# Feed-forward weight preparation: transposing DMAs issued from SyncE, the steps of a chunk regrouped, a second sign buffer

## The chip, the cores and the metric

The kernel runs on the eight cores of one Trainium2 chip. Each core takes a quarter of one of the two sequences (2048 tokens of 8192) in two rounds of 1024 tokens. All cores run the same program, and no core waits for another. The metric is the device time of the slowest core, in microseconds.

## What is computed

One transformer layer: layer norm, sliding-window attention with a two-step output projection, a residual, a second layer norm, and a feed-forward part with weights that are quantized to -1, 0 and 1. Only the last of these matters here:

```python
def _quantize(w):
    gamma = jnp.mean(jnp.abs(w))
    return jnp.clip(jnp.round(w / (gamma + EPS)), -1.0, 1.0)

def _bitlinear(x, w):
    return jnp.matmul(x, _quantize(w).T)

x1 = _bitlinear(x, w1)          # w1: 5632 x 2048
x2 = _bitlinear(x, w2)          # w2: 5632 x 2048
hidden = jax.nn.sigmoid(x1) * x2
return _bitlinear(hidden, w3)   # w3: 2048 x 5632
```

## The kernel before

The program is a list of operations for each engine, written in one order by `Builder.op`. Each engine takes its own operations strictly in the order in which the Python code emits them. An operation names the tokens that it waits for; the wait stands in the queue of the engine that issues the operation. That holds for DMAs too: a DMA whose wait isn't over holds up everything behind it on the queue of the engine that issues it.

After a first pass over the weights that computes the three means, each round runs the phases a to g. Phases a to f are layer norm, the projections, attention, the output projection and the second layer norm. Phase g (`ph_g`) is the feed-forward part, and it is the one that the change touches. It handles the 5632 hidden features in 44 chunks (NW) of 128, grouped in windows of 6 (SG), the last window having 2. The loop over the chunks of a window emits, for chunk c:

1. x1 of chunk c: 32 matmuls (L1220), which wait for the transposed w1 of the chunk.
2. `prep(c + 1)`: the loads, the quantization and the transposes of w1, w2 and w3 for the next chunk.
3. The sigmoid of x1 of chunk c on ScalarE (L1235).
4. x2 of chunk c in two halves of 16 matmuls (L1245), both into the same PSUM columns. After each half VectorE multiplies it with the sigmoid into the hidden tile (L1256). The second half waits until the first has been read.

When the chunks of a window are done, x3 is computed for the 8 token tiles: 192 matmuls (L1275), which VectorE adds to the residual in 16 operations of 1024 columns (L1290).

`prep` calls `prep_w12` for w1, `prep_w12` for w2 and `prep_w3` for w3. Each of these works in two halves of 1024 columns. In the kernel before a half is emitted as a whole, then the next:

- a load of 512 KB from SyncE into one of two staging slots (L1135 for w1 and w2, L1167 for w3). It waits until the slot's last reader is done.
- the quantization, in `quant_half`. For w1 and w3 ScalarE takes two signs (L1112 into the buffer `O_S1`, L1117 into a slot of `O_QD`), and VectorE adds them (L1120). For w2 VectorE does all of it in three operations (L1097, L1103, L1107). `O_QD` has two slots; the slot is taken again only when the transpose that read it has landed (`sq_free`).
- a transposing DMA from SBUF to SBUF, issued from ScalarE (L1147 for w1 and w2, L1182 for w3). It waits for the quantized half and, in the first half, for the matmuls that last read the destination.

The one buffer `O_S1` means that L1112 of a half waits for L1120 of the half before it (`self._s1_rd`).

Of the kernel before, what the change touches and what calls it, by code (L numbers as in the profile page):

```python
# [11 lines left out]
AF = mybir.ActivationFunctionType  # L12
# [35 lines left out]
O_W1T, O_W2T, O_FST, O_SGM, O_S1, O_QD, O_HID = (  # L48
    0, 4096, 8192, 12288, 14336, 16384, 18432)
O_S1B = 15360  # L50
NQD = 2


class Builder:
# [1018 lines left out]
    def ph_g(self, r):  # L1073
        P = self
        nwin = (NW + SG - 1) // SG
        stg_free = [None, None]
        sq_free = [None, None, None]
        self._s1_rd = None
        self._s1b_rd = None
        self._qd_n = 0  # L1080
        w1t_free = [None, None]
        w2t_free = [None, None]
        w3_free = [self.T_LN2] * 7
# [11 lines left out]
        def quant_half(src_off, wsel, dst, t_ld, extra=()):  # L1095
            if wsel == 1:
                ta = P.op("vector", lambda e: e.tensor_scalar(  # L1097
                    out=P.bf(O_S1B, 1024), in0=P.f32(src_off, 1024),
                    scalar1=P.invg[:, 1:2], scalar2=0.5,
                    op0=ALU.mult, op1=ALU.is_ge),  # L1100
                    waits=[t_ld, self.T_GAMMA] + list(extra) +
                    [self._s1b_rd])
                tb = P.op("vector", lambda e, dst=dst: e.tensor_scalar(  # L1103
                    out=dst, in0=P.f32(src_off, 1024),
                    scalar1=P.invg[:, 3:4], scalar2=0.5,
                    op0=ALU.mult, op1=ALU.is_ge), waits=[ta])
                tc = P.op("vector", lambda e, dst=dst: e.tensor_tensor(  # L1107
                    out=dst, in0=P.bf(O_S1B, 1024), in1=dst,
                    op=ALU.subtract), waits=[tb])
                self._s1b_rd = tc  # L1110
                return tc, tb
            t1 = P.op("scalar", lambda e: e.activation(  # L1112
                out=P.bf(O_S1, 1024), in_=P.f32(src_off, 1024), func=AF.Sign,
                bias=P.b_m05[:], scale=P.invg[:, wsel:wsel + 1]),
                waits=[t_ld, self.T_GAMMA, self.t_consts] + list(extra) +
                [self._s1_rd])
            t2 = P.op("scalar", lambda e, dst=dst: e.activation(  # L1117
                out=dst, in_=P.f32(src_off, 1024), func=AF.Sign,
                bias=P.b_p05[:], scale=P.invg[:, wsel:wsel + 1]), waits=[t1])
            t3 = P.op("vector", lambda e, dst=dst: e.tensor_tensor(  # L1120
                out=dst, in0=P.bf(O_S1, 1024), in1=dst,
                op=ALU.add), waits=[t2])
            self._s1_rd = t3
            return t3, t2


        def prep_w12(c, wsel, fw_in, dst_base, free_list, war):
            sl = c % 2
            dst = dst_base + sl * 2048
            toks = []  # L1130
            for hf in range(2):
                ssl = self.gst % 2
                self.gst += 1
                t_ld = P.op("sync", lambda e, c=c, hf=hf, ssl=ssl,
                            fw_in=fw_in: e.dma_start(  # L1135
                                out=P.f32(O_FST + ssl * 2048, 1024),
                                in_=fw_in[c * 128:(c + 1) * 128,
                                          hf * 1024:(hf + 1) * 1024]),
                            dma=f"dF{ssl}", waits=[stg_free[ssl], war])
                qsl = self._qd_n % NQD  # L1140
                self._qd_n += 1
                t_q, t_sf = quant_half(O_FST + ssl * 2048, wsel,
                                       P.bf(O_QD + qsl * 1024, 1024), t_ld,
                                       extra=[sq_free[qsl]])
                stg_free[ssl] = t_sf
                t_tr = P.op("scalar", lambda e, dst=dst, hf=hf, qsl=qsl:
                            e.dma_start(  # L1147
                                out=P.bf(dst + hf * 1024, 1024)
                                .rearrange("p (cc q) -> p cc q", q=128),
                                in_=P.bf(O_QD + qsl * 1024, 1024)  # L1150
                                .rearrange("p (cc q) -> p cc q", q=128),
                                transpose=True),
                            dma=f"dT{qsl}",
                            waits=[t_q, free_list[sl] if hf == 0 else None])
                sq_free[qsl] = t_tr
                toks.append(t_tr)
            return dst, toks

        def prep_w3(c, war):
            sl = c % 7  # L1160
            dst = O_W3A + sl * 2048
            toks = []
            for hf in range(2):
                ssl = self.gst % 2
                self.gst += 1
                t_ld = P.op("sync", lambda e, c=c, hf=hf, ssl=ssl:
                            e.dma_start(  # L1167
                                out=P.f32(O_FST + ssl * 2048, 1024)
                                .rearrange("p (m q) -> p m q", q=128),
                                in_=P.fw3_in  # L1170
                                .rearrange("(m p) (cc q) -> p m cc q",
                                           p=128, q=128)
                                [:, hf * 8:(hf + 1) * 8, c, :]),
                            dma=f"dF{ssl}", waits=[stg_free[ssl], war])
                qsl = self._qd_n % NQD
                self._qd_n += 1
                t_q, t_sf = quant_half(O_FST + ssl * 2048, 2,
                                       P.bf(O_QD + qsl * 1024, 1024), t_ld,
                                       extra=[sq_free[qsl]])
                stg_free[ssl] = t_sf  # L1180
                t_tr = P.op("scalar", lambda e, dst=dst, hf=hf, qsl=qsl:
                            e.dma_start(  # L1182
                                out=P.bf(dst + hf * 1024, 1024)
                                .rearrange("p (m q) -> p m q", q=128),
                                in_=P.bf(O_QD + qsl * 1024, 1024)
                                .rearrange("p (m q) -> p m q", q=128),
                                transpose=True),
                            dma=f"dT{qsl}",
                            waits=[t_q, w3_free[sl] if hf == 0 else None])
                sq_free[qsl] = t_tr  # L1190
                toks.append(t_tr)
            return dst, toks
# [12 lines left out]
        for win in range(nwin):  # L1205
# [4 lines left out]
            for cw in range(ncw):  # L1210
# [6 lines left out]
                for kc in range(NKC):  # L1217
                    for nn in range(2):
# [8 lines left out]
                                    waits=[tk1[0], tk1[1], self.T_LN2,  # L1227
                                           x1ps_rd[cpar], self.T_E,
                                           out_guard[0] if cpar else None]
# [3 lines left out]
                if c + 1 < NW:  # L1233
                    prep(c + 1)
                t_sg = P.op("scalar", lambda e, x1ps=x1ps: e.activation(  # L1235
                    out=P.f32(O_SGM, 1024), in_=x1ps,
                    func=AF.Sigmoid, scale=0.5),
                    waits=[t_x1, hid_rd[cw], self.T_LN2, x2ps_rd])
                x1ps_rd[cpar] = t_sg
                t_hd = None  # L1240
                for nn in range(2):
                    t_x2 = None
                    for kc in range(NKC):
# [8 lines left out]
                                    waits=[tk2[0], tk2[1], x2ps_rd]  # L1252
                                    if kc == 0 else [],
# [3 lines left out]
                                    out=P.bf(O_HID + cw * 1024 + nn * 512,  # L1257
                                             512),
                                    in0=P.f32(O_SGM + nn * 1024, 512),
                                    in1=P.P1[:, 1024:1536], op=ALU.mult),  # L1260
                                waits=[t_x2, t_sg] + ([hid_rd[cw]]
                                                      if nn == 0 else []))
# [4 lines left out]
            for j in range(NT):  # L1267
                for dh in range(2):
                    pco = dh * 1024
                    t_m = None  # L1270
                    for half in range(2):
                        for cw in range(ncw):
# [9 lines left out]
                                waits=[hid_t[cw], w3tk[cw][0], w3tk[cw][1],  # L1282
                                       out_ev[(j, dh)],
                                       out_ev[((j - 1) % NT, dh)]]
                                if (cw == 0 and half == 0) else
                                ([hid_t[cw], w3tk[cw][0], w3tk[cw][1]]
                                 if cw == 0 else [w3tk[cw][0], w3tk[cw][1]]),
# [3 lines left out]
                                   out=P.f32(O_X + j * 4096 + dh * 2048,  # L1291
                                             1024),
                                   in0=P.P0[:, pco:pco + 1024], scalar=0.5,
                                   in1=P.f32(O_X + j * 4096 + dh * 2048,
                                             1024),
                                   op0=ALU.mult, op1=ALU.add),
                               waits=[t_m, out_ev[(j, dh)]])
# [7 lines left out]
            if win == nwin - 1:  # L1305
                for j in range(NT):
# [5 lines left out]
                                         in_=P.f32(O_X + j * 4096, 2048)),  # L1312
                                     dma=f"dST{j}",
                                     waits=[out_ev[(j, 0)], out_ev[(j, 1)]])
# [109 lines left out]
```

How the kernel before makes its waits and increments, by code:

```python
                    def body(eng):  # L101
                        hi = {}
                        for waits, fn, incs in self.ops[ename]:
                            for (n, v) in waits:
                                if hi.get(n, 0) >= v:
                                    continue
                                eng.wait_ge(self.semh[n], v)
                                hi[n] = v
                            ins = fn(eng)
                            for (n, k) in incs:
                                ins.then_inc(self.semh[n], k)
```

## Time and profile before

| | us |
|---|---|
| median of 2 timed runs | 8142.4 (8140.54 to 8144.25) |
| the profiled execution | 8028.61 |
| its span on the slowest core, core 7 | 8027.1 |
| spans of the eight cores | 7988.1 to 8027.1 |

Names in the rows: PE is TensorE's matmuls, PEld its weight loads, DVE is VectorE, ACT is ScalarE, POOL is GpSimd. A q behind an engine's name (ACTq, SPq) means its instruction queue: the issue of a DMA, or a wait in the queue. `arena` is the one SBUF tensor in which all the buffers named above lie, so an SBUF-to-SBUF transpose is arena<-arena and a weight load arena<-ffn_w. Times in a timeline count from the start of the span. The feed-forward part of round 0 lies at 2534 to 4301 us, that of round 1 from 6255 us to the end.

### The profile page before, as it was taken

Reading aid. Unit: us, or ns where it says so; the run is one execution under the profiler, and the core shown is the slowest. Engines: PE = TensorE matmul, PEld = TensorE weight load, DVE = VectorE, ACT = ScalarE, POOL = GpSimd, SP = SyncE. Lnnn points to the kernel's source line nnn. Section 1 sums busy time; section 2 is a strip of 40 time slices with the busy share of each in tenths; the row PEclk is TensorE's granted clock in tenths of the full one; section 3 lists DMA queues with packets and bytes.
Section 4 is the critical chain, followed back from the end, with each engine's and each line's share of the span. In section 5 each row is a group of like instructions: output and inputs, shape, how many; then the busy total and the mean of one; then the engine's idle time right before and its main releaser. Section 6 shows DMA issues by size and latency. Waiting matters only on the chain.

```text
span 8027.1 us, 59615 instructions; the slowest of 8 cores (7988.1 to 8027.1 us)
## 1 busy us (share of the span) xinstructions
PE 4433.9 (55%) x20148; PEld 1989.8 (25%) x20148; DVE 2459.5 (31%) x4159; ACT 1662.5 (21%) x2088; POOL 104.3 (1%) x149
## 2 busy tenths in 40 slices
PE   0003447748884555556653436776887355655666
PEld 0002113323332222222221212332333122222222
DVE  4553353311113222232323254331112223322333
ACT  0003112211003232222222111221002322223221
POOL 0000000000000000000000000000000000000000
PEclk9998655559996777777776555557998677777878
DMA  7771100023342565555554100003442555556554
GB/s 227 255 237 54 20 2 4 3 63 63 58 67 61 115 140 119 116 115 115 115 128 126 28 6 3 3 3 84 67 71 37 122 117 115 114 125 135 114 113 120
DMA packets 927034, 718.78 MB, mean 90 GB/s; under 512 B 597984, under 2 KB 851952, under 8 KB 904208
## 3 DMA queue, kind: packets, MB, share of 16 engines
q1 hardware_dynamic: 278224, 477.44, 19.9%
q10 hardware_dynamic: 559104, 138.81, 11.9%
q0 software_dynamic: 89408, 98.71, 7.9%
q8 instruction: 167, 2.74, 0.1%
q14 instruction: 131, 1.07, 0.0%
HBM read 657.89 MB, written 16.78 MB: 84 GB/s over the span
## 4 chain that ended last, share of the span: by engine, by line
PE 43%; DVE 16%; DMA 16%; ACT 13%; issue 6%; ACTq 6%; DVEq 1%; POOL 0%; SPq 0%; POOLq 0%
PE P L1011 11%; PE P L1275 7%; PE P L1245 6%; DMA arena<-arena 6%; DMA arena<-ffn_w 5%; ACT arena L1117 4%; ACT arena L1112 4%; DVE arena L1120 3%; PE P L969 3%; DMA arena<-out_w 3%; ACTq L1182 3%; ACTq L1147 3%; PE PT L375 2%; PE P L762 2%; PE P L772 2%
## 5 line engine op out<-in xcount | busy, mean ns | idle before, releaser
L1245 PE MATMUL P<-arena 128*128 128x512 bf16 x2816 | 821.0, 457 | 1468.5 <-DVE arena L1256 1468.5
L1112 ACT ACTIVATE arena<-arena,b_m,invg 128x1024 bf16<-128x1024 f32 x352 | 435.6, 1237 | 2271.7 <-issue 1787.9
L1011 PE MATMUL P<-arena 128*128 128x512 bf16 x4096 | 885.3, 379 | 7.0 <-ACT arena L985 7.0
L1245 PEld LDWEIGHTS P<-arena 128*128 128x128 bf16 x2816 | 313.5, 114 | 1961.7 <-issue 1756.4
L1220 PE MATMUL P<-arena 128*128 128x512 bf16 x2816 | 624.9, 380 | 28.0 <-DMA arena<-arena 28.0
L1275 PE MATMUL P<-arena 128*128 128x512 bf16 x2816 | 614.9, 379 | 6.9 <-DVE arena L1290 5.4
L1120 DVE TENSOR_TENSOR arena<-arena 128x1024 bf16<-128x1024 bf16 x352 | 243.0, 690 | 1125.0 <-ACT arena L1117 1125.0
L1022 DVE TENSOR_TENSOR arena<-arena,P 128x512 f32<-128x512 f32 x256 | 176.2, 688 | 1224.7 <-PE P L1011 1224.7
L375 PE MATMUL PT<-idn,arena 128*128 128x128 bf16 x1152 | 145.5, 306 | 695.6 <-DVE arena L690 269.8
L1011 PEld LDWEIGHTS P<-arena 128*128 128x128 bf16 x4096 | 400.2, 98 | 492.2 <-issue 10.8
L1117 ACT ACTIVATE arena<-arena,b_p,invg 128x1024 bf16<-128x1024 f32 x352 | 436.4, 1240 | 33.4 <-ACT arena L1112 0.8
L1290 DVE SCALAR_TENSOR_TENSOR arena<-P,arena 128x1024 f32<-128x1024 f32 x256 | 312.1, 1224 | 315.7 <-PE P L1275 313.7
L969 PE MATMUL P<-arena 128*128 128x512 bf16 x1024 | 239.9, 399 | 260.0 <-DMA arena<-out_w 260.0
L1220 PEld LDWEIGHTS P<-arena 128*128 128x128 bf16 x2816 | 276.0, 98 | 362.4 <-issue 32.2
L985 ACT ACTIVATE arena<-P 128x512 bf16<-128x512 f32 x256 | 152.8, 597 | 1015.6 <-PE P L969 1015.6
L789 ACT ACTIVATE arena<-P 128x640 bf16<-128x640 f32 x256 | 180.2, 704 | 866.2 <-PE P L784 866.1
L1275 PEld LDWEIGHTS P<-arena 128*128 128x128 bf16 x2816 | 273.5, 98 | 345.6 <-issue 19.9
L1256 DVE TENSOR_TENSOR arena<-arena,P 128x512 bf16<-128x512 f32 x176 | 121.0, 688 | 766.3 <-PE P L1245 544.6
L314 PE MATMUL P<-ones_cf,red 128*1 128x1 f32 x6 | 0.6, 163 | 589.6 <-DVE red L311 589.6
L762 PE MATMUL P<-arena 128*128 128x128 bf16 x1024 | 150.6, 301 | 290.2 <-DVE arena L833 251.3
L288 DVE TENSOR_REDUCE gacc<-arena 128x1 f32<-128x2048 f32 x104 | 237.7, 2286 | 228.7 <-DMA arena<-ffn_w 228.6
L375 PEld LDWEIGHTS PT<-idn,arena 128*128 128x128 bf16 x1152 | 111.3, 137 | 734.0 <-issue 734.0
(126 smaller groups left out, 3958.6 us busy)
## 6 DMA issues: line engine op xcount, KB each, us to landing
arena<-ffn_w SPq DMA_DIRECT2D x528, 512.0 KB, 4.2
arena<-ffn_w SPq DMA_DIRECT2D x120, 1024.0 KB, 6.0
arena<-out_w POOLq DMA_DIRECT2D x64, 1024.0 KB, 12.4
arena<-h SPq DMA_DIRECT2D x40, 1024.0 KB, 6.1
arena<-out_w POOLq DMA_DIRECT2D x8, 2048.0 KB, 24.6
out<-arena SPq DMA_DIRECT2D x16, 1024.0 KB, 5.6
arena<-ffn_w SPq DMA_DIRECT2D x16, 768.0 KB, 4.3
arena<-arena ACTq DMA_TRANSPOSE x528, 4.5
```

What stands on the lines that cost most here:

```text
L375: lambda e, c=c: e.transpose(P.PT[:, c * 128:(c + 1) * 128], src_fn(c), P.iden[:]),
L762: e.matmul(psB[:, c * 128:(c + 1) * 128], P.bf(O_KT + (j + c) * 128, 128), P.bf(O_QTN + (j * H + hh) * 128, 128), start=(c == 0), stop=False),
L969: kc=kc, pco=pco: e.matmul(P.P1[:, pco:pco + 512], P.bf(O_W1G + kc * 2048 + oc * 128, 128), P.bf(O_ATT + (g * 4 + kc) * 1024 + th * 512, 512),
L1011: e.matmul(P.P0[:, (j % 4) * 512: (j % 4) * 512 + 512], P.bf(O_Y1 + kc2 * 1024 + j * 128, 128), P.bf(O_W2QS[s3] + (kc2 % 8) * 512, 512), s ...
L1112: t1 = P.op("scalar", lambda e: e.activation(out=P.bf(O_S1, 1024), in_=P.f32(src_off, 1024), func=AF.Sign, bias=P.b_m05[:], scale=P.invg[: ...
L1117: t2 = P.op("scalar", lambda e, dst=dst: e.activation(out=dst, in_=P.f32(src_off, 1024), func=AF.Sign, bias=P.b_p05[:], scale=P.invg[:, ws ...
L1120: t3 = P.op("vector", lambda e, dst=dst: e.tensor_tensor(out=dst, in0=P.bf(O_S1, 1024), in1=dst, op=ALU.add), waits=[t2])
L1147: e.dma_start(out=P.bf(dst + hf * 1024, 1024) .rearrange("p (cc q) -> p cc q", q=128), in_=P.bf(O_QD + qsl * 1024, 1024) .rearrange("p (cc ...
L1220: x1ps=x1ps: e.matmul(x1ps[:, nn * 512:(nn + 1) * 512], P.bf(d1 + kc * 128, 128), P.bf(O_LN2T + kc * 1024 + nn * 512, 512), start=(kc == 0 ...
L1245: e.matmul(P.P1[:, 1024:1536], P.bf(d2 + kc * 128, 128), P.bf(O_LN2T + kc * 1024 + nn * 512, 512), start=(kc == 0), stop=(kc == NKC - 1)),
L1275: pco=pco, dh=dh, half=half, ncw=ncw: e.matmul(P.P0[:, pco + half * 512: pco + half * 512 + 512], P.bf(O_HID + cw * 1024 + j * 128, 128), ...
L1290: e.scalar_tensor_tensor(out=P.f32(O_X + j * 4096 + dh * 2048, 1024), in0=P.P0[:, pco:pco + 1024], scalar=0.5, in1=P.f32(O_X + j * 4096 + ...
```

## The change

Four edits, all in phase g:

- The transposing DMAs are issued from the queue of SyncE and no longer from that of ScalarE.
- In `prep_w12` and `prep_w3` the steps are regrouped: first both loads, then both quantizations, then both transposes, where it was load, quantization, transpose for each half.
- The first sign of a half goes alternately into `O_S1` and a new buffer `O_S1C`, so that L1112 waits for the sum of two halves ago.
- `O_S1C` takes the last 1024 columns of the arena, behind the w3 slots.

Sizes, numbers of operations and what each computes stay as they were. The core of the diff (`prep_w3` is changed as `prep_w12` is):

```diff
 O_S1B = 15360
+O_S1C = 88064
@@ quant_half
-            t1 = P.op("scalar", lambda e: e.activation(
-                out=P.bf(O_S1, 1024), in_=P.f32(src_off, 1024), func=AF.Sign,
+            pp = self._s1_ping
+            self._s1_ping ^= 1
+            s1o = O_S1 if pp == 0 else O_S1C
+            t1 = P.op("scalar", lambda e, s1o=s1o: e.activation(
+                out=P.bf(s1o, 1024), in_=P.f32(src_off, 1024), func=AF.Sign,
...
-                [self._s1_rd])
+                [self._s1_rd[pp]])
...
-            self._s1_rd = t3
+            self._s1_rd[pp] = t3
@@ prep_w12
-            toks = []
+            lds, qts, qsls = [], [], []
             for hf in range(2):
                 ssl = self.gst % 2
                 self.gst += 1
                 t_ld = P.op("sync", ...,
                             dma=f"dF{ssl}", waits=[stg_free[ssl], war])
+                lds.append((t_ld, ssl))
+            for hf in range(2):
+                t_ld, ssl = lds[hf]
                 qsl = self._qd_n % NQD
                 self._qd_n += 1
+                qsls.append(qsl)
                 t_q, t_sf = quant_half(O_FST + ssl * 2048, wsel,
                                        P.bf(O_QD + qsl * 1024, 1024), t_ld,
                                        extra=[sq_free[qsl]])
                 stg_free[ssl] = t_sf
-                t_tr = P.op("scalar", lambda e, dst=dst, hf=hf, qsl=qsl:
+                qts.append(t_q)
+            toks = []
+            for hf in range(2):
+                qsl = qsls[hf]
+                t_tr = P.op("sync", lambda e, dst=dst, hf=hf, qsl=qsl:
                             e.dma_start(..., transpose=True),
                             dma=f"dT{qsl}",
-                            waits=[t_q, free_list[sl] if hf == 0 else None])
+                            waits=[qts[hf], free_list[sl] if hf == 0
+                                   else None])
                 sq_free[qsl] = t_tr
```

## Rows read from the trace of the kernel before

**Rows 1.** The page, part 1: busy time of each engine, share of the span.
```profile
PE 4433.9 (55%) x20148; PEld 1989.8 (25%) x20148; DVE 2459.5 (31%) x4159; ACT 1662.5 (21%) x2088; POOL 104.3 (1%) x149
```

**Rows 2.** Waits, 3000 to 3500 us: who waited for whom, total, times, longest.
```profile
ACT arena L1112 <- issue: 252.8, 28, 48.4
...
PE P L1245 <- DVE arena L1256: 200.7, 12, 18.1
...
DVE arena L1097 <- DMA arena<-arena: 34.8, 12, 4.5
```

**Rows 3.** Timeline of one chunk: start us, us, engine, line, operation [idle before].
```profile
3110.74 1.24 ACT L1112 ACTIVATE arena<-arena,b_m,invg 128x1024 bf16<-128x1024 f32 x1 [7.28 <-issue]
3112.07 1.24 ACT L1117 ACTIVATE arena<-arena,b_p,invg 128x1024 bf16<-128x1024 f32 x1
...
3114.18 8.99 ACTq L1147 DMA_TRANSPOSE arena<-arena  x3
...
3119.45 0.75 DVE L1097 TENSOR_SCALAR arena<-arena,invg 128x1024 bf16<-128x1024 f32 x1 [3.02 <-DMA arena<-arena]
...
3123.32 1.24 ACT L1112 ACTIVATE arena<-arena,b_m,invg 128x1024 bf16<-128x1024 f32 x1 [10.02 <-issue]
...
3131.60 1.23 ACTq L1182 DMA_TRANSPOSE arena<-arena  x1
3132.94 1.02 ACT L1235 ACTIVATE arena<-P 128x1024 f32<-128x1024 f32 x1 [2.21 <-issue]
...
3141.52 0.69 DVE L1256 TENSOR_TENSOR arena<-arena,P 128x512 bf16<-128x512 f32 x1 [6.77 <-PE P L1245]
```

**Rows 4.** The sigmoid's line in the feed-forward part of round 0: count, first and last start.
```profile
L1235 ACT ACTIVATE arena<-P x44: 1023/1023/1025, 2590.4 to 4272.7; 128x1024 f32<-128x1024 f32 x44
```

**Rows 5.** The chain across a window's end: start us, us, what.
```profile
3231.70 1.03 ACT arena L1235
...
3282.05 1.23 ACTq L1147
...
3305.40 1.03 ACT arena L1235
```

**Rows 6.** Timeline of the last two chunks of round 1, for which nothing is prepared.
```profile
7978.73 1.02 ACT L1235 ACTIVATE arena<-P 128x1024 f32<-128x1024 f32 x1 [2.21 <-issue]
7993.14 1.02 ACT L1235 ACTIVATE arena<-P 128x1024 f32<-128x1024 f32 x1 [13.38 <-PE P L1220]
```

**Rows 7.** Waits of SyncE's queue, 3000 to 3500 us.
```profile
SPq L107 <- ACT arena L1117: 366.0, 48, 50.6
SPq L107 <- DVE arena L1103: 82.0, 24, 6.4
```

**Rows 8.** L1135, all loads of w1 and w2: issue in ns, then issue to landing.
```profile
L1135 SPq DMA_DIRECT2D arena<-ffn_w x352: 327/328/433, 2452.0 to 7959.0; - x176
...
DMA to landing us min/median/max: 3.5/4.1/5.3
```

**Rows 9.** L1135, two loads issued 0.4 us apart at 2452 us.
```profile
DMA to landing us min/median/max: 3.7/4.1/4.6
```

**Rows 10.** The transpose issued at 3080.36 in the timeline; landing of the one at 3109.3.
```profile
3080.36 9.83 ACTq L1147 DMA_TRANSPOSE arena<-arena  x3
...
DMA to landing us min/median/max: 3.1/3.1/3.1
```

**Rows 11.** L1167, a load of w3 from 3081.9 us; then one from 3088.2 us.
```profile
DMA to landing us min/median/max: 6.1/6.1/6.1
...
DMA to landing us min/median/max: 4.1/4.1/4.1
```

**Rows 12.** Timeline at the start of the feed-forward part of round 0.
```profile
2534.26 1.23 ACT L1112 ACTIVATE arena<-arena,b_m,invg 128x1024 bf16<-128x1024 f32 x1
...
2590.35 1.02 ACT L1235 ACTIVATE arena<-P 128x1024 f32<-128x1024 f32 x1
```

More of the change, by code:

```diff
@@ L1077, in ph_g @@
         sq_free = [None, None, None]
-        self._s1_rd = None
+        self._s1_rd = [None, None]
         self._s1b_rd = None
+        self._s1_ping = 0
         self._qd_n = 0
@@ L1119, in quant_half @@
                 bias=P.b_p05[:], scale=P.invg[:, wsel:wsel + 1]), waits=[t1])
-            t3 = P.op("vector", lambda e, dst=dst: e.tensor_tensor(
-                out=dst, in0=P.bf(O_S1, 1024), in1=dst,
+            t3 = P.op("vector", lambda e, dst=dst, s1o=s1o: e.tensor_tensor(
+                out=dst, in0=P.bf(s1o, 1024), in1=dst,
                 op=ALU.add), waits=[t2])
-            self._s1_rd = t3
+            self._s1_rd[pp] = t3
             return t3, t2
@@ L1161, in prep_w3 @@
             dst = O_W3A + sl * 2048
-            toks = []
+            lds, qts, qsls = [], [], []
             for hf in range(2):
@@ L1174, in prep_w3 @@
                             dma=f"dF{ssl}", waits=[stg_free[ssl], war])
+                lds.append((t_ld, ssl))
+            for hf in range(2):
+                t_ld, ssl = lds[hf]
                 qsl = self._qd_n % NQD
                 self._qd_n += 1
+                qsls.append(qsl)
                 t_q, t_sf = quant_half(O_FST + ssl * 2048, 2,
@@ L1180, in prep_w3 @@
                 stg_free[ssl] = t_sf
-                t_tr = P.op("scalar", lambda e, dst=dst, hf=hf, qsl=qsl:
+                qts.append(t_q)
+            toks = []
+            for hf in range(2):
+                qsl = qsls[hf]
+                t_tr = P.op("sync", lambda e, dst=dst, hf=hf, qsl=qsl:
                             e.dma_start(
@@ L1188, in prep_w3 @@
                             dma=f"dT{qsl}",
-                            waits=[t_q, w3_free[sl] if hf == 0 else None])
+                            waits=[qts[hf], w3_free[sl] if hf == 0
+                                   else None])
                 sq_free[qsl] = t_tr
```

## The prediction, made before the changed kernel ran

> **What bounds the kernel now.** The page's part 1 comes first, and it names no bound: TensorE is at work 55% of the span and no other engine over 31% [rows 1]. So the question is which queue of waits sets the pace of the stretch that the change touches. The waits of one stretch of the feed-forward part show it. TensorE stands for 200.7 us of 500 before L1245, 12 times, always for L1256, the product with the sigmoid; ScalarE stands 252.8 us before L1112 for "issue", which is a transposing DMA in its own queue that waits [rows 2].
>
> The timeline shows why [rows 3]. ScalarE's order for a chunk is: the quantization and six transposes of the next chunk, then the sigmoid of this one. Each transpose waits in ScalarE's queue for VectorE, and issuing it takes 1.23 us. The sigmoid at 3132.94 us starts only when the last transpose (3131.60) is issued. Behind the sigmoid come L1256, the second half of x2 and L1256 again (3141.52), and only then VectorE adds the signs for the next transpose. It is one loop through ScalarE's queue, VectorE and TensorE's second half.
>
> Its period: 44 sigmoids start between 2590.4 and 4272.7 us, so 43 gaps make 1682.3 us [rows 4]. Seven of them hold a window's end, each 3305.40 - 3231.70 = 73.7 us [rows 5]. One is the last, with nothing to prepare, 7993.14 - 7978.73 = 14.4 us [rows 6]. The other 35 take (1682.3 - 7 x 73.7 - 14.4)/35 = **32.9 us**.
>
> Loads are not in this loop. SyncE's queue waits for L1117 or L1103, the last readers of a staging slot, for 448 of 500 us [rows 7]: each load is issued as soon as a slot is free, a whole half ahead, and flies while the other half is quantized. Among the waits of the stretch none is for a weight load; L1097 of w2 and, after 10.02 us, L1112 of w3 [rows 3] wait for the slot of a transpose that hasn't landed or hasn't been issued.
>
> **The change, part by part.**
>
> *Transposes off ScalarE's queue; signs in pairs; second buffer.* ScalarE now takes the four signs of w1 in a row, and later the four of w3. Starts of two signs are 3112.07 - 3110.74 = 1.33 us apart. From the last sign's start to the transpose's issue, with VectorE's sum between, it is 3114.18 - 3112.07 = 2.11 us [rows 3]. So a matrix of w1 or w3 takes 3 x 1.33 + 2.11 = 6.10 us from its first sign to the issue of its second transpose. For w2, a half takes from L1097 at 3119.45 to its transpose, which ends the group of three at 3114.18 + 8.99 and takes 1.23, so starts at 3121.94: 2.48 us, and 4.96 for two.
>
> *Transposes into SyncE's queue, ahead of the next loads.* This is where the cost is. SyncE's order becomes: two loads of w1, two transposes of w1, two loads of w2, two transposes, two of w3, two transposes, and so on. The second transpose of a matrix waits for its quantized half, and both loads of the next matrix stand behind it. Their staging slots have been free for long, but the load can't be issued. So three times in a chunk nothing of the next matrix is on its way when the last is done, and the whole load is exposed. (The same holds for the transposes' own waits on the destination: the matmuls that they wait for are a chunk or a window old, and cost nothing.)
>
> What is exposed each time, from the start of the second transpose: its issue, to the next instruction 3132.94 - 3131.60 = 1.34 us [rows 3]; the load from issue to landing; and 0.10 us from landing to the first sign, an estimate from the usual step between engines (L1117 of 3112.07 ends at 3113.31; 2.11 - 1.24 = 0.87 us to the transpose holds a sum of 0.69 us and two such steps). Issuing a transpose on SyncE isn't seen before; I take ScalarE's 1.23, not the 0.33 of a load [rows 8], since it is the same transfer.
>
> The load's latency is the uncertain term. Its median is 4.1 us for w1 and w2 [rows 8]. Of two loads issued together the first lands after 3.7 us, the second after 4.6 [rows 9]: 512 KB ahead on the same queue cost 0.9 us. Ahead of our load now runs a transpose of 256 KB, issued 1.34 us before, which alone lands after 3.1 us [rows 10]. I take 0.5 us for it: 4.6 us for w1 and w2. For w3, a load with no transpose just ahead landed after 4.1 us; with one issued 1.5 us ahead (3080.36 against 3081.9), after 6.1 us [rows 10, 11]. I take 4.9. The bounds for all: below 3.7 and 4.1, above 6.1.
>
> Of the two queues the Trainium skill (DMA: Bandwidth & Descriptors, "Issuing engines are not separate DMA queues") says that transfers of all issuing engines share the same DMA engines, so that moving an issue saves only the sequencer's time. By that alone the sum would be 6 x 1.23 = 7.4 us less per chunk on ScalarE, 25.5 us. The 6.1 us of rows 11, on a queue of its own, agree about the sharing; but the rule leaves out what stands behind the waiting instruction.
>
> The new loop, from second transpose to second transpose:
> - w1: 1.34 + 4.6 + 0.10 + 6.10 = 12.14
> - w2: 1.34 + 4.6 + 0.10 + 4.96 = 11.00
> - w3: 1.34 + 4.9 + 0.10 + 6.10 = 12.44
>
> Together **35.6 us** per chunk, against 32.9. It is a loop of SyncE's queue and the quantization; the sigmoid is no longer in it. The sigmoid, L1256, half of x2 and L1256 take 3141.52 + 0.69 - 3132.94 = 9.3 us [rows 3] from the last sign of w3. VectorE is wanted for the sum of the next w1 after 0.87 + 1.34 + 4.6 + 0.1 + 2.6 = 9.5 us, and could be 1.4 us later without moving the second transpose. So TensorE's half lies just under the load; if it didn't, that would cost what it is late beyond 1.4 us. Freeing ScalarE buys nothing: it now waits for loads.
>
> **The sum.** Regular gaps: 2 x 35 x (35.58 - 32.9) = +188 us. Across a window's end, both kernels wait for VectorE behind L1290. In the new one the second transpose starts at 3282.05 + 1.34 = 3283.39, that of w2 11.00 later, the first sign of w3 after 6.34, and four signs and a step (5.28) later, at 3306.0, comes the sigmoid, against 3305.40 [rows 5]: +0.6 us, 14 times, +8. At the start of a round two chunks are prepared before the first sigmoid: 6.10 + 11.00 + 12.44 + 12.14 + 11.00 + 6.34 + 5.28 + 1.3 (the table load before it, in the 56.1 too) = 65.6 against 2590.35 - 2534.26 = 56.1 us [rows 12]: +9.5, twice, +19. In all **+215 us** on the profiled execution's 8028.6. That execution is 114 us below the median of the timed runs, 8142.4; I add the difference to the median: **8357 us**, 2.6% slower.
>
> **Rivals.**
>
> *A. The load moves only when the transposes ahead on its queue have landed.* Then a first sign comes 3.1 + 4.1 + 0.10 = 7.3 us after the transpose instead of 6.04 (w3: 7.55 for 6.34). The chunk takes 39.3 us: 70 x 6.4 + 14 x 3.1 + 2 x 15.7 = +522, **8664 us**. For it: the 6.1 us [rows 11]. Against it: that transpose had a load ahead of it, and the two loads issued together overlap on one queue [rows 9]. The Trainium skill (the same page, "Queues, rings and completion order") has descriptors taken in the ring's order but lets a later one end first, which forbids nothing here.
>
> *B. No change to speak of.* The loads land in 3.7 us (w3: 4.1), since nothing else runs beside them. The chunk takes 11.24 + 10.10 + 11.64 = 33.0 us, the windows' ends gain what the starts lose: +0, **8142 us**. It decides below 34.8 us a chunk (136 of 163 us, 2% of the median, over 70 gaps, after the 27 us of ends and starts), so at loads 0.25 us shorter than mine. For it: the first of a pair [rows 9]. Against it: those loads had no transpose ahead.
>
> *C. Faster: SyncE's waits are over before it comes to them,* and loads fly as before. Then a chunk is the sigmoid's way of 9.3, two sums and a step 1.5, w2 1.34 + 4.96, w3 1.34 + 5.3: about 24 us, so -620 us, **7520 us**. This is what the Trainium skill's rule on issuing engines amounts to. It wins from 30.6 us a chunk down, with over a third of the 14 us of exposed loads hidden. Against it: the order in the diff; no load is emitted ahead of the transposes of the matrix before.
>
> **How the numbers follow.** My forecast has 0.48, A 0.18, B with its neighbours within 2% 0.30, C 0.04. All of the forecast's cases above 34.8 us a chunk and A are slower by over 2%, about what a measurement of this kernel tells from no change: 0.66; within 2% 0.30; faster 0.04. With every load at its upper bound of 6.1 us the sum would be 8703 (39.8 us a chunk, +561), with every load at the lower one 8142 (B). The range 8165 to 8610 leaves out the shortest loads and C below, and the longest loads and the end of A above.
>
> **What would show it.** In the trace of the changed kernel: sigmoids 35.6 us apart in a window; SyncE's queue waiting for L1120 and L1107; ScalarE's L1112 idle for a weight load (arena<-ffn_w) three times a chunk for w1, w2 on VectorE and w3, 4 to 5 us each; the wait of TensorE before L1245 longer by some 3 us, not gone; transposes of 1.2 us on SPq. It is wrong if a transpose on SPq takes much less than 1.2 us, if loads land in under 4.3 us behind a transpose, or if L1112 starts within 5 us of the transpose before it.

## The result

| | median, us | range, runs |
|---|---|---|
| before | 8143.57 | 8024.82 to 8395.45, 10 |
| changed | 8294.44 | 8174.28 to 8468.35, 11 |

The ratio is **1.022**, with a 95% interval of 1.014 to 1.030: slower by 2.2%, where 2.6% and 8357 us were forecast. The interval lies wholly above 1, so the change is a loss; whether it is more than 2% it leaves open. In some executions of either kernel one die or both run at a lower clock and take longer, which is why every ratio here leaves such executions out, while the medians in the table keep them and differ by 1.9%. The lines below are of a second profile of the changed kernel, called k0 (spans 8141.5 to 8201.1 us on the eight cores; 8201.1 on core 2, against 8027.1 before).

In the changed kernel's line numbers L1140 and L1181 are the loads, L1117 and L1122 the two signs, L1125 their sum, L1099 to L1109 VectorE's part of w2, L1160 and L1204 the transposes, L1258 the sigmoid, L1268 the matmuls of x2 and L1279 the product.

The waits of the changed kernel (k0) from 3000 to 3500 us, who waited for whom, total, times, longest:

```profile
ACT arena L1117 <- DMA arena<-ffn_w: 362.8, 24, 57.2
...
PE P L1268 <- DVE arena L1279: 220.2, 12, 20.8
...
DVE arena L1099 <- DMA arena<-ffn_w: 80.6, 13, 7.8
```

and those of SyncE's queue in the same stretch:

```profile
SPq L108 <- DVE arena L1125: 270.6, 46, 47.8
SPq L108 <- DVE arena L1109: 92.0, 26, 7.0
```

Against [rows 2, 7] the two queues have changed places. ScalarE's wait "for issue", which was a transpose standing in its own queue, is gone. What it waits for now is a weight load, arena<-ffn_w, which stood in no wait of before. And SyncE, which used to wait for the last reader of a staging slot, now waits for the sums, so with a transpose at the head of its queue. TensorE's wait before x2 went from 16.7 to 18.4 us each time (200.7/12, 220.2/12).

The chain through one chunk (k0; start us, us, what) shows it as a loop:

```profile
3089.65 1.23 SPq L1204
...
3090.99 4.29 DMA arena<-ffn_w
...
3095.47 1.25 ACT arena L1117
...
3101.37 1.24 SPq L1160
...
3102.70 4.05 DMA arena<-ffn_w
...
3106.99 0.76 DVE arena L1099
...
3111.98 1.23 SPq L1160
...
3113.27 5.68 DMA arena<-ffn_w
...
3119.14 1.25 ACT arena L1117
```

Three times the same: the second transpose of a matrix, at once the load of the next, a flight of 4 to 6 us with nothing else to do, then the signs (for w2, VectorE's part). Neither the sigmoid nor a matmul is in this chunk's chain. From 3000 to 3500 us the matmuls of x2 have 5.9% of the chain, for 14.0% before.

The sigmoid's line in round 0 (k0): count, first and last start.

```profile
L1258 ACT ACTIVATE arena<-P x44: 1001/1002/1023, 2584.7 to 4357.9; 128x1024 f32<-128x1024 f32 x44
```

These are 1773.2 us where [rows 4] make 1682.3. From here on "a chunk" is the mean of the 70 gaps between the sigmoids' starts inside windows, over both rounds of the slowest core. It was **32.7 us** before and is **35.1** now. A gap across a window's end went from 74.7 to 74.3 us, the preparation of the first two chunks of a round from 56.1 and 54.8 to 67.3 and 63.1. So 70 x 2.4 - 14 x 0.4 + 11.2 + 8.3 = 182 us, and the profiled spans differ by 174. Core 2 is among the slower ones of k0 here: the eight cores take 34.5 to 35.2 us a chunk, those of before 32.5 to 32.8.

### The profile page after: what moved, and what is told of

It is laid out like the page before. It is cut to its first block, busy times and chain, and to the rows that moved or that the text cites. A ratio compares the mean times of both kernels' runs of the same rounds, so it can differ in the third digit from the quotient of the medians.

```text
span 8348.0 us, 59871 instructions; the slowest of 8 cores (8304.6 to 8348.0 us)
## 1 busy us (share of the span) xinstructions
PE 4702.2 (56%) x20148; PEld 2050.5 (25%) x20148; DVE 2471.8 (30%) x4159; ACT 1643.6 (20%) x2088; POOL 104.3 (1%) x149
## 4 chain that ended last, share of the span: by engine, by line
PE 39%; DMA 22%; DVE 15%; ACT 11%; issue 8%; SPq 4%; another core or an unknown queue 1%; DVEq 1%; ACTq 0%; POOL 0%; POOLq 0%
DMA arena<-ffn_w 17%; PE P L1012 12%; PE P L1298 8%; ACT arena L1117 5%; PE P L970 3%; SPq L1160 3%; ACT arena L1122 2%; DMA arena<-out_w 2%; PE P L763 2%; PE PT L376 2%; PE P L773 2%; PE P L769 2%; DVE arena L1099 2%; DVE arena L1105 2%; PE P L1268 2%
## 5 line engine op out<-in xcount | busy, mean ns | idle before, releaser
L1268 PE MATMUL P<-arena 128*128 128x512 bf16 x2816 | 860.8, 474 | 1530.1 <-DVE arena L1279 1526.7
L1012 PE MATMUL P<-arena 128*128 128x512 bf16 x4096 | 977.3, 407 | 7.0 <-ACT arena L986 7.0
L1117 ACT ACTIVATE arena<-arena,b_m,invg 128x1024 bf16<-128x1024 f32 x352 | 433.9, 1233 | 2697.6 <-DMA arena<-ffn_w 2697.5
L1268 PEld LDWEIGHTS P<-arena 128*128 128x128 bf16 x2816 | 320.7, 116 | 2055.7 <-issue 1942.6
L1243 PE MATMUL P<-arena 128*128 128x512 bf16 x2816 | 686.4, 407 | 20.6 <-DMA arena<-arena 20.6
L1298 PE MATMUL P<-arena 128*128 128x512 bf16 x2816 | 677.8, 406 | 6.9 <-DVE arena L1313 5.4
L1125 DVE TENSOR_TENSOR arena<-arena 128x1024 bf16<-128x1024 bf16 x352 | 242.3, 692 | 1147.7 <-ACT arena L1122 1147.6
L1012 PEld LDWEIGHTS P<-arena 128*128 128x128 bf16 x4096 | 421.6, 103 | 562.7 <-issue 312.6
L1122 ACT ACTIVATE arena<-arena,b_p,invg 128x1024 bf16<-128x1024 f32 x352 | 436.5, 1240 | 33.4 <-ACT arena L1117 0.8
L970 PE MATMUL P<-arena 128*128 128x512 bf16 x1024 | 258.8, 422 | 276.0 <-DMA arena<-out_w 276.0
L1243 PEld LDWEIGHTS P<-arena 128*128 128x128 bf16 x2816 | 290.4, 103 | 401.7 <-issue 221.1
L1298 PEld LDWEIGHTS P<-arena 128*128 128x128 bf16 x2816 | 288.2, 103 | 393.8 <-issue 226.6
L1099 DVE TENSOR_SCALAR arena<-arena,invg 128x1024 bf16<-128x1024 f32 x176 | 132.6, 753 | 559.8 <-DMA arena<-ffn_w 550.4
```

Of the source, the lines that this page charges most:

```text
L970: kc=kc, pco=pco: e.matmul(P.P1[:, pco:pco + 512], P.bf(O_W1G + kc * 2048 + oc * 128, 128), P.bf(O_ATT + (g * 4 + kc) * 1024 + th * 512, 512),
L1012: e.matmul(P.P0[:, (j % 4) * 512: (j % 4) * 512 + 512], P.bf(O_Y1 + kc2 * 1024 + j * 128, 128), P.bf(O_W2QS[s3] + (kc2 % 8) * 512, 512), s ...
L1099: ta = P.op("vector", lambda e: e.tensor_scalar(out=P.bf(O_S1B, 1024), in0=P.f32(src_off, 1024), scalar1=P.invg[:, 1:2], scalar2=0.5, op0= ...
L1117: t1 = P.op("scalar", lambda e, s1o=s1o: e.activation(out=P.bf(s1o, 1024), in_=P.f32(src_off, 1024), func=AF.Sign, bias=P.b_m05[:], scale= ...
L1122: t2 = P.op("scalar", lambda e, dst=dst: e.activation(out=dst, in_=P.f32(src_off, 1024), func=AF.Sign, bias=P.b_p05[:], scale=P.invg[:, ws ...
L1243: x1ps=x1ps: e.matmul(x1ps[:, nn * 512:(nn + 1) * 512], P.bf(d1 + kc * 128, 128), P.bf(O_LN2T + kc * 1024 + nn * 512, 512), start=(kc == 0 ...
```

## The experiments

Two theories. **One:** the cost is what stands behind a waiting transpose in SyncE's queue, the next matrix's loads, whose flight is exposed; what issues the transposes and what shares a queue's rings doesn't matter in itself. **The rival:** issuing transposes from SyncE, or on the queue of the loads, costs something in itself, or the regrouping does, or it is the bytes on the shared DMA engines.

The table has every kernel; what each was to show follows.

| kernel | ratio to before (95%) | a chunk, us |
|---|---|---|
| before | 1 | 32.7 |
| k0, the changed kernel | 1.017 (1.003 to 1.030) | 35.1 |
| e1, transposes back on ScalarE | 0.957 (0.949 to 0.966) | 29.3 |
| e2, before with transposes on SyncE | 1.221 (1.206 to 1.236) | 53.0 |
| e3, loads ahead of the transposes | none given | 32.0 |
| s1, one sign buffer | 1.043 (1.035 to 1.051) | 37.1 |
| s2, quarter loads | 0.969 (0.963 to 0.975) | 30.0 |
| s3, e1 with one sign buffer | 0.974 (0.970 to 0.979) | 30.3 |
| s4, before with two sign buffers | 1.001 (0.996 to 1.007) | 32.8 |
| x4, loads ahead, four slots of both kinds | 0.861 (0.854 to 0.869) | 20.5 |
| x5, the same, transposes on ScalarE | 0.914 (0.903 to 0.925) | 24.8 |
| y7, loads ahead, four quantized slots | 0.897 (0.881 to 0.913) | 23.4 |
| y8, loads ahead, four staging slots | 0.990 (0.972 to 1.008) | 32.9 |

### k0: the changed kernel again

> The changed kernel once more, for a profile to compare the others with. Both theories expect the result already known: about 2% slower than before, 34.7 us from sigmoid to sigmoid in a window, against 32.7 before.

1.017, and the first comparison's 1.022 lies in its interval. It gives the profile above.

### e1: the transposes back on ScalarE

```diff
-                t_tr = P.op("sync", lambda e, dst=dst, hf=hf, qsl=qsl:
+                t_tr = P.op("scalar", lambda e, dst=dst, hf=hf, qsl=qsl:
```

(in `prep_w12` and in `prep_w3`)

> The changed kernel with its transposes issued from ScalarE again; regrouping and second sign buffer stay. Theory 1 (weight loads stand behind the transposes in SyncE's queue): the loads fly ahead again, all of the loss goes, and since ScalarE no longer stops between the halves of w1 and w3 a chunk takes 28 to 30 us: ratio to before 0.96 (0.95 to 0.98). Rival (the regrouping costs, because both transposes of a matrix come late and together): no better than the changed kernel, 34 us or more a chunk, ratio 1.02 or above.

0.957, 29.3 us a chunk, inside both ranges. Its waits from 3000 to 3500 us:

```profile
ACT arena L1117 <- DMA arena<-arena: 331.9, 33, 52.5
...
DVE arena L1099 <- DMA arena<-arena: 59.1, 13, 8.1
```

No weight load is among them: the signs wait for the slot of a transpose that has yet to land. The regrouping was not what cost time; together with the second buffer it is a gain. The one edit of the change that costs time is the queue.

### e2: the queue alone

The kernel before, with `P.op("scalar", ...)` of the two transposes made `P.op("sync", ...)`; the halves stay one by one.

> The kernel before with one edit: its transposes are issued from SyncE, the halves stay one by one (load, quantization, transpose). Theory 1: now each of six halves of a chunk exposes its own load. Halves of w1 and w3 take 1.3 + 4.1 + 0.1 + 3.4 = 8.9 us, those of w2 8.0, so a chunk takes 52 us and the kernel is slower by some 1700 us, ratio 1.20 (1.17 to 1.23). Rival (issuing a transpose from SyncE costs a fixed amount, or transposes and loads on one ring disturb each other): the loss is that of the changed kernel, a few per cent, ratio 1.02 to 1.04, and the regrouping had no part in it.

1.221 and 53.0 us a chunk, against a worked-out 52. Here each half exposes its load, six a chunk, and the loss is 20.3 us a chunk for the changed kernel's 2.4. A fixed cost of a transpose on SyncE would be the same in both kernels, which issue six a chunk. This is the strongest of the runs against the rival. Its waits from 3000 to 3500 us, and those of its SyncE queue:

```profile
ACT arena L1112 <- DMA arena<-ffn_w: 388.3, 34, 47.5
...
DVE arena L1097 <- DMA arena<-ffn_w: 104.0, 18, 6.3
```

```profile
SPq L107 <- DVE arena L1120: 287.8, 34, 48.0
```

So the move to SyncE's queue alone is a loss of 20.3 us a chunk, most of which the regrouping, which pairs the loads, takes back.

### e3: the loads emitted ahead of the transposes

`prep_w12` and `prep_w3` are taken apart into their loads, their quantization (`quant`) and their transposes (`trans`), and `prep` emits them in a new order; `load_next` emits the two loads of the matrix that comes next, over the ends of chunks too.

```diff
-            d1, tk1 = prep_w12(c, 0, P.fw1_in, O_W1T, w1t_free, war0)
-            d2, tk2 = prep_w12(c, 1, P.fw2_in, O_W2T, w2t_free, None)
-            d3, tk3 = prep_w3(c, self.T_LN2 if c == 0 else None)
+            for m in range(3):
...
+                qts, qsls = quant(m, ahead.pop(0))
+                load_next()
+                out.extend(trans(m, c, qts, qsls))
```

> The changed kernel with the loads of the next matrix emitted ahead of the transposes of this one; the transposes stay on SyncE, the staging slots stay two. Theory 1: no load waits for a transpose, ScalarE's idle time before its first sign ends on the slot of a transpose and no longer on a weight load, a chunk takes about 29 us (28 to 31), ratio 0.96 (0.95 to 0.98). Rival (sharing one queue and ring costs, wherever the loads stand): a chunk stays at 34 to 35 us, ratio 1.02.

Two of its five executions count, 7915.44 and 7921.13 us, too few for an interval; the kernel before took 8022.83 to 8114.11 us beside them. A chunk takes 32.0 us, 3.1 less than in k0, where 29 (28 to 31) was expected. What ends the signs' wait is as expected, the landing of a transpose (3000 to 3500 us):

```profile
ACT arena L1122 <- DMA arena<-arena: 382.8, 26, 54.8
...
DVE arena L1104 <- DMA arena<-arena: 60.2, 13, 5.7
```

The gain fell short for a reason that I had not in the sum: the queue now holds something up in the other direction. The next matrix's loads go into the staging slots of this one, so the second of them waits for the last reader of this matrix's second half, and both transposes stand behind that load. The chain in e3 shows it (start us, us, what; L1122 and L1127 are the two signs, L1144 the load):

```profile
3062.89 1.25 ACT arena L1127
3064.20 0.34 SPq L1144
...
3064.63 4.31 DMA arena<-arena
...
3069.08 1.25 ACT arena L1122
```

The first half was quantized at 3062.45 us (its sum started at 3061.76 and took 0.69), but its transpose is issued at 3064.63, right behind the load that waited for L1127. Over both rounds the first transpose of a matrix starts 2.2 us at the median after its half is ready, for 0.07 in k0 and 0.08 in e1. No run puts the first transpose ahead of the second load, so what that would give back is not shown.

The second part is the transposes' flight. All of them in e3 for w1, w2 and w3, issue in ns (min/median/max) and us to landing, and then those of w1 and w2 in k0:

```profile
L1187 SPq DMA_TRANSPOSE arena<-arena x528: 1232/1724/3667, 2521.8 to 7867.3; - x176
DMA to landing us min/median/max: 3.0/4.8/7.1
```

```profile
L1160 SPq DMA_TRANSPOSE arena<-arena x352: 1231/1237/3289, 2520.8 to 8140.5; - x176
DMA to landing us min/median/max: 3.0/3.1/6.0
```

With loads in flight a transpose lands 1.7 us later than in k0. That alone doesn't speak for the rival: in e1, where the loads fly on another queue than the transposes, it is 4.5 us at the median. What e3 alone has is a longer issue, and only of the second transpose of a pair: 2.3 us at the median, for 1.2 of the first.

### s1: one sign buffer

```diff
-            self._s1_ping ^= 1
```

> The changed kernel with one sign buffer instead of two (the counter that alternates stands still). If the second buffer is worth what the steps say, the third sign of a pair of halves waits for VectorE's sum, 0.8 to 0.9 us more in w1 and again in w3: a chunk 1.7 us longer, 36.5 to 37 us, and the ratio to before 1.035 to 1.04. Rival (ScalarE has idle time, so the buffer buys nothing): as the changed kernel, 35 us a chunk.

1.043 and 37.1 us: 2.0 us a chunk more than k0 on the slowest cores, 2.3 as the mean of all eight, a little over the 1.7. A line that k0 doesn't have stands in its waits (3000 to 3500 us):

```profile
ACT arena L1116 <- DVE arena L1124: 102.5, 22, 42.9
```

ScalarE is idle most of the time, and its wait costs all the same, since the signs lie on the loop.

### s2: quarter loads

The two loads of each matrix take `hf * 1024:hf * 1024 + 256` (w3: 2 of the 8 blocks) instead of 1024 columns.

> The changed kernel with each weight load of the feed-forward part cut to a quarter of its columns (128 KB for 512); the rest of the staging slot keeps what was there, so the weights are not the reference's. All else stays. Theory 1 (three loads a chunk are exposed from issue to landing): each lands some 1.8 us earlier, at 2.3 to 2.9 us for 4.4, so a chunk is 5.4 us shorter, of which 0.6 us comes back since TensorE's half of x2 is then no longer hidden: 30.3 us (29 to 31.5), ratio 0.97 (0.955 to 0.985). Rival (the bytes on the shared engines or the issue of the transposes on SyncE set the pace, not the latency of these loads): less than 1 us a chunk is won, ratio 1.01 or above.

0.969 and 30.0 us a chunk. The loads of w1 and w2:

```profile
DMA to landing us min/median/max: 2.2/2.6/4.2
```

The first load of a pair lands after 2.8 us on average, for 4.5 in k0: 3 x 1.7 = 5.1 us, and a chunk is 5.1 us shorter. The latency of these three loads is on the path, microsecond for microsecond. That TensorE's half would come out from under the shorter load and give 0.6 us back was a miss: the product was late (the timeline, around the sum that it holds up):

```profile
3110.22 0.69 DVE L1279 TENSOR_TENSOR arena<-arena,P 128x512 bf16<-128x512 f32 x1 [6.61 <-PE P L1268]
3110.83 0.68 DVE L1125 TENSOR_TENSOR arena<-arena 128x1024 bf16<-128x1024 bf16 x1
...
3112.34 0.69 DVE L1125 TENSOR_TENSOR arena<-arena 128x1024 bf16<-128x1024 bf16 x1 [0.83 <-ACT arena L1122]
```

The first sum starts right behind the late product, but the second, on which the loop hangs, waits for ScalarE's sign and not for VectorE.

### s3 and s4: the two sign buffers apart

s3 is e1 without the alternation; s4 is the kernel before with the second buffer and its alternation alone.

> The regrouping alone: transposes on ScalarE, one sign buffer. It splits the gain of the kernel with transposes on ScalarE (28.5 us a chunk, ratio 0.957) between the regrouping and the second buffer. Theory: the signs of w1 wait anyway for the loop through TensorE, so the buffer counts only in w3, 0.9 us: 29.5 us a chunk, ratio 0.965 (0.955 to 0.98). Rival (the second buffer made the gain): 32 to 33 us, as before.

> The kernel before with the second sign buffer alone. Theory: in that order a transpose that waits for the sum stands ahead of the next sign in ScalarE's queue, so the sign could never have waited for the buffer: no change, 32.7 us a chunk, ratio 1.00 (0.99 to 1.01). Rival: the buffer frees ScalarE, a chunk is over 1 us shorter.

s3: 0.974 and 30.3 us; s4: 1.001 and 32.8 us. (The 28.5 us that the expectation gives for e1 is the median of its gaps; their mean is 29.3.) So the regrouping alone makes 2.4 us of e1's gain and the second buffer 1.0, or 1.3 as the mean of the eight cores; in the old order the buffer is worth nothing, since the transpose that waits for the sum stands ahead of the sign that the buffer would free.

### x4 and x5: what the loop is worth without its waits

e3 with the loads two matrices ahead, and four slots instead of two for the staging and for the quantized halves, in 6144 more columns of the arena. x4 issues the transposes from SyncE, x5 from ScalarE (`TENG = "scalar"`).

```diff
-ACOL = 89088
+ACOL = 95232
-NQD = 2
+NQD = 4
+NST = 4
+O_FSTS = (8192, 10240, 89088, 91136)
+O_QDS = (16384, 17408, 93184, 94208)
+TENG = "sync"
+AHEAD = 2
```

> Loads two matrices ahead, four staging slots and four slots for the quantized halves instead of two, transposes from SyncE. Theory 1: no sign and no VectorE operation of a matrix waits for a load or for a transpose of the matrix just before. What is left is the way from sigmoid to the second product (9.3 us), the sums and transposes of w1, the signs of w3 behind w1's slot, and some 22 us of DMA traffic a chunk: 22 to 26 us a chunk, ratio 0.91 (0.88 to 0.94). Rival (transposes on SyncE cost in themselves): no better than the loads-ahead kernel with two slots, 32 us a chunk, and clearly worse than the same with the transposes on ScalarE.

> The same with the transposes from ScalarE. Theory 1: the queue of the transposes matters only by what stands behind them. On ScalarE that is the signs of w3 and the sigmoid, which then wait for VectorE's part of w2, so this one is the same or slower than the one on SyncE: 23 to 28 us a chunk, ratio 0.92 (0.89 to 0.95). Rival: clearly faster than on SyncE, by over 1 us a chunk.

x4: **0.861**, median 6945.31 us, 20.5 us a chunk, better than the 22 to 26 and the 0.88 to 0.94 expected, and the version that beats both kernels. x5: 0.914, 24.8 us. The same transposes are 4.3 us a chunk better on SyncE than on ScalarE, once nothing that is needed soon stands behind them there. The waits of x4 from 3000 to 3500 us:

```profile
ACT arena L1122 <- DMA arena<-arena: 292.0, 32, 49.4
...
PE P L1265 <- DVE arena L1276: 91.3, 19, 9.4
```

and of x5 in the same stretch:

```profile
ACT arena L1122 <- issue: 262.7, 16, 53.3
...
PE P L1265 <- DVE arena L1276: 138.7, 16, 10.1
...
ACT arena L1255 <- issue: 39.7, 16, 3.4
```

In x5 ScalarE stands behind its own transposes again, as before the change, before the signs and before the sigmoid (L1255). TensorE's wait before x2 is 4.8 us each time in x4 (91.3/19), for 16.7 before. Its transposes take longer still than those of e3:

```profile
L1187 SPq DMA_TRANSPOSE arena<-arena x528: 1231/1906/5982, 2540.8 to 6894.7; - x176
DMA to landing us min/median/max: 3.0/5.9/9.6
```

The DMA engines' share from 3100 to 3400 us and the granted clock, in k0 and in x4:

```profile
3100.00:3400.00 300.00, 159.33 (x654) 68.18 (x665) 84.28 (x107) 74.78 (x64) 0.00 (x0) 0.77 0.48 119
```

```profile
3100.00:3400.00 300.00, 244.87 (x1054) 107.33 (x1075) 127.03 (x159) 116.18 (x99) 0.00 (x0) 0.93 0.76 168
```

The columns behind the times are PE, PEld, DVE, ACT and POOL with their busy us, then granted clock, DMA share and GB/s. In k0 the DMA engines were busy 0.48 of the time and so not the limit; in x4 0.76, which makes some 16 us of DMA work in a chunk of 20.5, where I had expected 22. The granted clock rose too, from 0.77 to 0.93, each a mean over stretches at either of the two levels, 1.2 and 2.4 GHz. It explains little of the gain where TensorE stands in the loop: the way from a sigmoid to the end of the second product takes 8.0 us at the median in x4, for 8.7 in k0 and 8.6 before.

### y7 and y8: which slots

x4 with `NST = 2` and one matrix ahead (y7), and x4 with `NQD = 2` (y8).

> The loads-ahead kernel with transposes on SyncE, two staging slots, and four slots for the quantized halves instead of two. Its relative with two of each took 32.0 us a chunk, and there ScalarE's signs waited for the landing of a transpose. If that slot is what is left of the loop, four of them take most of the step to the kernel with four of both (20.5 us a chunk): 21 to 24 us a chunk, ratio 0.88 (0.86 to 0.91). Rival (the second pair of loads in flight makes the step): 30 us a chunk or more, ratio 0.96 or above.

> The same with four staging slots, loads two matrices ahead, and two slots for the quantized halves. If the slot of the quantized half is what is left of the loop, this buys next to nothing over the loads-ahead kernel: 31 to 32.5 us a chunk, ratio 0.97 to 0.98. Rival: 24 us a chunk or less, ratio 0.91 or below.

y7: 0.897 and 23.4 us; y8: 0.990 and 32.9 us, slightly worse than the 31 to 32.5 expected, and no better than e3. The slots for the quantized halves were what was left of the loop, as the waits of e3 said; the staging slots, with the loads two matrices ahead, are worth 2.9 us only behind them. In y7 the signs wait for weight loads once more, which is what x4's second pair of staging slots then takes away (3000 to 3500 us):

```profile
ACT arena L1122 <- DMA arena<-ffn_w: 326.5, 49, 52.8
```

## Why the prediction was right, step by step

- **The bound of before.** The loop through ScalarE's queue: worked out as 32.9 us, 32.7 as the mean of all gaps. s4 and x5 show two sides of it: a buffer changes nothing while the waiting transpose stands in the queue, and a transpose there costs ScalarE's next signs.
- **Where the cost comes from.** Loads behind waiting transposes: shown by e2 (six exposed loads, +20.3 us), s2 (shorter loads, gain equal to the shortening) and e3 (loads ahead, the wait for them gone).
- **The terms.** In k0, medians over the chunks of both rounds, for w1, w2 and w3: second transpose to load 1.33, 1.33, 1.28 us (1.34 taken); load to landing 4.21, 4.60, 4.30 (4.6, 4.6, 4.9); landing to first operation 0.20, 0.23, 0.20 (0.10); from there to the second transpose 5.91, 5.00, 5.90 (6.10, 4.96, 6.10). The sum was 35.6 and the mean gap is 35.1 (the medians add up to less, since some loads take up to 6.2 us). That it came so near is in part luck: the loads together were 0.65 us shorter than taken in their means (1.0 in their medians) and the quantization 0.3 shorter, while the three steps behind a landing were 0.3 longer. w1's load was put too long by 0.4. For w3's load I gave 0.8 us more than the shortest one seen, but the 6.1 us of [rows 11] belonged to a load that flew beside transposes coming before and after it, and in the new order it flies behind one only. And the signs: I took the step from a second sign to the next first one as 1.33 like the others [rows 3], and it is 1.15 where no wait lies between. In all +215 us were forecast, and the profiled spans differ by 174.
- **The signs of being wrong.** One of them came: loads in under 4.3 us behind a transpose. w1's landed after 4.21 us, and on core 0 w2's too. It was set too tightly, 0.3 us under the estimate; the loads were still exposed whole, as s2 shows. And TensorE's wait before x2 grew by 1.7 us and not by some 3.
- **Issue on SyncE.** 1.23 us, as on ScalarE [rows 3].
- **Hidden work.** The second sum of w1, not the first, decides; TensorE's half stayed hidden even in s2.
- **Ends and starts.** +0.6 us at a window's end was -0.4 (the two sums follow one another on VectorE there, and the loads were faster); +9.5 at a round's start was +11.2 and +8.3.
- **Rivals.** A, that a load starts when the transposes have landed, would have given 39.3 us a chunk; the loads behind a transpose land after 4.2 to 4.6 us, so it is out. B, a change within 2%, isn't excluded: its loads of 3.7 and 4.1 us are (they came 0.2 to 0.9 us later), but it decides below 34.8 us a chunk, six of k0's eight cores lie there, and the intervals of both ratios reach below 2%. That the forecast and not B's neighbourhood has the measured 2.2% rests on a few tenths of a us a load. C didn't come from this change. Its size is what x4 reaches, by another order and more slots: from 32.7 to 20.5 us a chunk.

The Trainium skill (DMA: Bandwidth & Descriptors, "Issuing engines are not separate DMA queues") says that another issuing engine saves only the sequencer's time on the issue. The runs agree that the engine in itself brings little, but they put the weight elsewhere: with the same transfers, 32.7 against 53.0 us a chunk (before, e2) and 24.8 against 20.5 (x5, x4) hang on what waits behind them in the two queues. The Trainium skill (the same page, "Queues, rings and completion order") has one queue's descriptors taken in order. e3's transposes behind two loads, landing after 4.8 us for 3.1, would agree, but e1's, with the loads on another queue, land after 4.5, so no run here shows that order.

One thing stays open: why issuing a transpose takes longer when loads are ahead of it on the queue. It is the second transpose of a pair that does: at the median 1.2 us in k0, 2.3 in e3 and 3.3 in x4 (6.0 at most), while the first takes 1.2 in all three. The DMA engines' load alone is not the reason: in x5, with no loads on the transposes' queue and the same DMA share (0.77 from 2700 to 3700 us, x4 0.78), the second takes 1.4 us at the median, though one took 7.1. What in the queue makes it wait, no run shows.

## What to carry to other kernels

A DMA that waits on a semaphore belongs in a queue where nothing that is needed soon stands behind it: before moving one, write down the new order of that queue and ask which loads it now holds back. The cost is the flight of each load held back, once for each point where the two meet, so pairing loads halves it and emitting the next loads ahead of the wait removes it. But a load emitted ahead can have a wait of its own, for its slot, and then the transpose stands behind the load (2.2 us each time in e3). Then look again at what ends the wait: here it was the slot of the quantized half, and only with four of those did the order pay (20.5 us a chunk for 32.7).

## What the runs showed of the hardware that I had not expected

- A load of 512 KB issued 1.3 us behind a transpose of 256 KB on the same queue lands after 4.2 to 4.6 us at the median, hardly later than one with the queue to itself (4.1, [rows 8]), and the transposes, which took 4.4 to 4.6 us when loads flew beside them on the other queue, land after 3.1.
- The issue of a transpose isn't a constant: 1.24 us at the median in k0, where the loads ahead have landed; 1.7 in e3 and 1.9 in x4, where two loads stand just ahead on the same queue, up to 6.0 us. The first behind them still takes 1.2, the second 2.3 and 3.3.
